# GpSimd weights and adds the second half's gathered expert rows, and the first half's attention is reordered

**Profile.** The page is one execution under the profiler, slowest core; times in us unless marked ns, Lnnn a source line. Parts: engine busy times, 40 slices in busy tenths (PEclk is TensorE's granted clock), DMA queues, the critical chain, the costliest instruction groups (busy, mean ns, idle before and its releaser), DMA issues.

```text
span 664.8 us, 10475 instructions
## 1 busy us (share of the span) xinstructions
PE 532.5 (80%) x3644; PEld 383.4 (58%) x3644; DVE 391.8 (59%) x1100; ACT 237.5 (36%) x424; POOL 231.5 (35%) x279
## 2 busy tenths in 40 slices
PE   4068885658879999989999972435997988999997
PEld 3025443525448999979998962322464534455576
DVE  5937886578845664424776358588245397122366
ACT  0035553125513333333333442114663436423311
POOL 2599986037704037704764057500000003000000
PEclk9569997559969999989999995558999899999999
DMA  7950000001153578858886371100000000000011
GB/s 209 296 173 1 2 1 1 0 17 52 54 166 118 169 222 261 255 171 239 256 268 194 115 301 52 40 0 1 0 1 0 2 0 0 9 9 16 17 32 48
DMA packets 60811, 62.63 MB, mean 94 GB/s; under 512 B 6243, under 2 KB 52323, under 8 KB 60515
## 3 DMA queue, kind: packets, MB, share of 16 engines
q1 hardware_dynamic: 56674, 53.71, 26.5%
q0 software_dynamic: 4096, 8.40, 4.1%
HBM read 43.74 MB, written 18.35 MB: 93 GB/s over the span
## 4 chain that ended last, share of the span: by engine, by line
PE 61%; DVE 22%; POOL 5%; issue 5%; ACT 3%; DMA 3%; SPq 1%; DVEq 0%; POOLq 0%; ACTq 0%
PE bank L1007 8%; PE big L997 7%; PE bank L1183 7%; PE big L1168 7%; PE low L1204 5%; POOL slots_in L461 4%; PE big L843 3%; PE bank L862 3%; PE bank L866 2%; PE low L819 2%; PE low L1155 2%; PE low L791 2%; PE bank L873 2%; DVE x L1533 1%; PE bank L804 1%
## 5 line engine op out<-in xcount | busy, mean ns | idle before, releaser
L1428 DVE SCALAR_TENSOR_TENSOR area_h<-area_h,big 128x1024 f32<-128x1024 f32 x46 | 56.1, 1220 | 67.3 <-ACT area_h L612 66.5
L1007 PE MATMUL bank<-area_w,area_h 128*128 128x128 f32 x736 | 90.6, 277 | 0.8 <-DVE area_h L1428 0.8
L997 PE MATMUL big<-area_w 128*128 128x256 f32 x368 | 90.0, 389 | 1.2 <-ACT area_w L608 1.2
L461 POOL DMA_INDIRECT slots_in<-area_z,pos x64 | 61.6, 962 | 77.6 <-DVE pos L1502 58.7
L612 ACT ACTIVATE area_h<-big 128x1024 f32<-128x1024 f32 x46 | 47.1, 1024 | 114.3 <-PE big L997 114.3
L1007 PEld LDWEIGHTS bank<-area_w,area_h 128*128 128x128 f32 x736 | 86.5, 193 | 1.0 <-DVE area_h L1428 1.0
L997 PEld LDWEIGHTS big<-area_w 128*128 128x128 f32 x368 | 68.3, 196 | 9.6 <-ACT area_w L608 1.8
L1183 PE MATMUL bank<-area_h,w_down 128*128 128x512 f32 x128 | 60.6, 609 | 0.0
L710 ACT ACTIVATE area_h<-big 128x512 f32<-128x512 f32 x64 | 38.0, 597 | 57.3 <-PE big L1168 57.1
L478 POOL TENSOR_SCALAR z<-x,rstd,shift 128x128 f32<-128x128 f32 x16 | 8.1, 516 | 125.8 <-DVEq L1697 87.4
L1380 DVE TENSOR_REDUCE neg_max<-low 128x16 bf16<-128x1024 f32 x32 | 39.1, 1221 | 14.4 <-PE low L819 14.4
(11 more groups left out here) (246 smaller groups left out, 970.5 us busy)
## 6 DMA issues: line engine op xcount, KB each, us to landing
area_w<-in_w SPq DMA_DIRECT2D x46, 512.0 KB, 3.8
slots_in<-zero_e SPq DMA_DIRECT2D x2, 2944.0 KB, 15.2
area_w<-slots_in SPq DMA_DIRECT2D x46, 128.0 KB, 3.8
slots_out<-area_w SPq DMA_DIRECT2D x46, 128.0 KB, 3.7
x<-in_x SPq DMA_DIRECT2D x8, 256.0 KB, 5.0
w_up<-in_w_up SPq DMA_DIRECT2D x1, 2048.0 KB, 7.9
w_down<-in_w_down SPq DMA_DIRECT2D x1, 2048.0 KB, 13.1
out<-x SPq DMA_DIRECT2D x16, 128.0 KB, 1.8
```

The source lines that it names most:

```text
L461: pool.indirect_dma_start(out=slots_in[g], out_offset=bass.IndirectOffsetOnAxis(ap=pos[:, k, t:t + 1], axis=0), in_=z_all[:, t, :], in_off ...
L997: ins = mm(big[u][:, f * SW:(f + 1) * SW], wb[:, r, f * P:(f + 1) * P], xt[:, u, :], start=True, stop=True)
L1007: ins = mm(bank[2 + u][:, t * D:(t + 1) * D], hid0[:, u, f, t * P:(t + 1) * P], wb[:, r, F + f * D:F + (f + 1) * D], start=(f == 0), stop= ...
L1428: dve.scalar_tensor_tensor(hid0[:, u, :, :], hid0[:, u, :, :], 1.0, big[u][:, :].rearrange("p (f n) -> p f n", f=FC), ALU.add, ALU.mult).t ...
```

**Old kernel.**

| what | value |
|---|---|
| median of 3 runs | 664.36 us (662.85 to 664.5) |
| the profiled execution, its own time | 666.63 us |
| its span | 664.8 us |
| TensorE busy, VectorE, ScalarE, GpSimd | 532.5, 391.8, 237.5, 231.5 us |
| share of the chain of waits: PE, DVE, POOL | 61%, 22%, 5% |
| span 395 to 441 us: TensorE busy, granted clock | 11.8 us, 0.50 from 401 on |
| span 431 to 441 us: VectorE busy, GpSimd busy | 9.23 us, 0 us |
| first up products of the fourth layer | 468.41 us, 7.13 us for 16 matmuls |
| statistics and layer norm between the marks of VectorE | 456.56 to 460.45 us |
| last marks' products on TensorE | 466.70 us |

**Task.**

```python
def moe_top2(x, Wg, W1, W2):                      # L0_ffn
    h = x.reshape(-1, d)
    scores, idx = jax.lax.top_k(h @ Wg.T, 2)
    scores = softmax(scores)
    act = silu(einsum('nd,edf->enf', h, W1))
    out = einsum('enf,efd->ned', act, W2)
    return sum(scores[:, :, None] * take_along_axis(out, idx), axis=1)

x = x + tanh(g_xattn[0]) * xattn0(layernorm(x), ctx, ...)   # 16 heads, masked
x = x + tanh(g_ffn[0])   * moe_top2(layernorm(x), ...)      # 8 experts, 2 for each token
x = x + tanh(g_xattn[1]) * xattn1(layernorm(x), ctx, ctx, ...)   # 1 head, 64 keys
x = x + tanh(g_ffn[1])   * expert_choice(layernorm(x), ...) # 8 experts, each takes its 64 best tokens
# x: 16 batches x 256 tokens x 128, float32
```

**Patch.** GpSimd, behind its 32 gathers, multiplies each gathered row by its weight in place, adds the two rows of a tile, and adds the sum to x; VectorE only takes the statistics, for 8 tiles behind marks 4 to 7 and for 8 behind the last mark, and the layer norm of the second half moves from mark 5 to behind the last mark. ScalarE waits for the last blocks' stores before it picks. In the first half's attention TensorE computes the values of chunk 0 before the scores of chunk 3, and of chunk 1 before the weights of chunk 2; VectorE starts chunk 0's addition before chunk 3's maximum.

```diff
--- before.py
+++ after.py
@@ -272,7 +272,7 @@
             pe_k pe_v pe_c consts keys_in vals_in c_in ln1_in bias_in act_in pool_setup masks_ready
             a_keys16 a_keys a_z a_xb a_tz a_zt a_qm a_q16 a_q a_s a_max a_tm a_mt a_p2 a_exp a_av a_on a_pj a_read
             x_done dve pool held_dve held_act held_pe
-            r_z k_zd k_za p_z p_again ln4_in ln3_in ln2_in r_tz r_zt r_lg r_d r_exp
+            r_z k_zd k_za p_z p_mul p_sum p_add p_again ln4_in ln3_in ln2_in r_tz r_zt r_lg r_d r_exp
             b_hot b_rank b_read b_pos xs_clear b_sc0 b_sc1 b_tx b_xt b_up b_tanh b_act b_y b_yr b_add
             c_z c_tz c_zt c_s c_max c_exp c_tp c_pt c_o c_read
             d_pr d_rows d_best d_cols d_z d_hot d_ht d_sel d_xg d_xge
@@ -479,6 +479,18 @@
                                              ALU.mult, ALU.add)
                 ins.then_inc(s["p_again"], 1)
 
+            def weighted(i):
+
+                t = GT[0] + i
+                pool.wait_ge(last_in[i], 32)
+                for k in range(2):
+                    row = y_last[:, 2 * i + k, :]
+                    pool.tensor_scalar(row, row, part[:, k, t:t + 1], None, ALU.mult).then_inc(s["p_mul"], 1)
+                pool.wait_ge(s["p_mul"], 2 * i + 2)
+                pool.tensor_tensor(y_last[:, 2 * i, :], y_last[:, 2 * i, :], y_last[:, 2 * i + 1, :], ALU.add).then_inc(s["p_sum"], 1)
+                pool.wait_ge(s["p_sum"], i + 1)
+                pool.tensor_tensor(x[:, t, :], x[:, t, :], y_last[:, 2 * i, :], ALU.add).then_inc(s["p_add"], 1)
+
             def gather(g):
                 tiles0 = G0[g]
                 for n in range(NB0[g] + NBS[g] - DEEP, NB0[g] + NBS[g]):
@@ -532,6 +544,8 @@
             pool.wait_ge(s["ln3_in"], 1)
             normed_again(range(0, HC), 3, "c_z")
             gather(1)
+            for i in range(GT[1]):
+                weighted(i)
             pool.wait_ge(s["ln4_in"], 2)
             for b in range(HB, B):
                 normed_pair(b)
@@ -752,6 +766,8 @@
                     if i > 0:
                         take(half, i - 1)
 
+            for n in range(NALL - DEEP, NALL):
+                act.wait_ge(kept[n % DEEP], nth(n, n % DEEP))
             picks(0, range(HB + 1))
             experts(0, 0)
             for e in range(E):
@@ -1082,14 +1098,17 @@
             c_tz(3)
             b_down(n + 1, (n + 1) % 2, (n + 1) % DEEP)
             pe.wait_ge(s["pool_setup"], 3 + TPB)
-            for c in range(HC):
-                c_scores(c)
+            c_scores(0)
+            c_scores(1)
             c_weights(0)
+            c_scores(2)
+            c_values(0)
             c_weights(1)
-            for c in range(HC):
+            c_scores(3)
+            c_values(1)
+            for c in range(2, HC):
+                c_weights(c)
                 c_values(c)
-                if c + 2 < HC:
-                    c_weights(c + 2)
 
             def d_route(c):
                 if c >= HC:
@@ -1523,17 +1542,18 @@
             def combine(t):
 
                 for m in (2 * t, 2 * t + 1):
-                    i = m - 2 * GT[0]
-                    if i < 0:
-                        dve.wait_ge(gathered[m % RING], 16 * (m // RING + 1))
-                    else:
-                        dve.wait_ge(last_in[i // 2], 32)
+                    dve.wait_ge(gathered[m % RING], 16 * (m // RING + 1))
                     wait(dve, s["b_add"], m)
-                    rows = yg[:, m % RING, :] if i < 0 else y_last[:, i, :]
-                    dve.scalar_tensor_tensor(x[:, t, :], rows, part[:, m % 2, t:t + 1], x[:, t, :],
+                    dve.scalar_tensor_tensor(x[:, t, :], yg[:, m % RING, :], part[:, m % 2, t:t + 1], x[:, t, :],
                                              ALU.mult, ALU.add).then_inc(s["b_add"], 1)
                 dve.wait_ge(s["b_add"], 2 * t + 2)
                 tile_stats(t, 1)
+
+            def added_stats(tiles):
+
+                for t in tiles:
+                    dve.wait_ge(s["p_add"], t - GT[0] + 1)
+                    tile_stats(t, 1)
 
             def block_work(n):
 
@@ -1613,29 +1633,23 @@
                                             bank[1][rows, 0:2 * S].rearrange("p (n b k h) -> p n b k h", n=2, b=HB, k=FC)[:, :, :, :, i]))
                 link_all()
 
-            first = GT[0]
-            for c in range(HC):
-                c_max(c)
-            for c in range(HC):
+            c_max(0)
+            c_max(1)
+            c_max(2)
+            c_add(0)
+            c_max(3)
+            for c in range(1, HC):
                 c_add(c)
-                combine(first + c)
             layer_norm(4, slice(0, HT))
             dve.sem_inc(s["ln4_in"], 1)
             normalize(4, 0, CT, "k_zd", z_of(0))
             normalize(4, 2 * CT, CT, "k_zd", z_of(2))
-            combine(first + 4)
-            combine(first + 5)
             shifted(0)
-            combine(first + 6)
             gated_tokens(0)
-            combine(first + 7)
             rows_in(0)
             for i in range(CAP // 8):
                 eight_best(i)
-                if i in (1, 3, 5):
-                    combine(first + 8 + i // 2)
             numbers()
-            combine(first + 11)
             slots_in_columns(0)
 
             def column(n, b, k):
@@ -1715,10 +1729,10 @@
 
             for b in range(HB):
                 mark(b, b % 2, free=b >= 2)
-                if 2 <= b < 6:
-                    combine(first + 10 + b)
-                if b == 5:
-                    layer_norm(3, slice(HT, T))
+                if b >= 4:
+                    added_stats(range(HT + 2 * b - 8, HT + 2 * b - 6))
+            added_stats(range(HT + 8, T))
+            layer_norm(3, slice(HT, T))
             for c in range(HC, CHUNKS):
                 normalize(3, CT * c, CT, "c_z", z_of(c))
             for e in range(E):
```

**Outcome.** Change in run time: -1.0%.

| | before | after |
|---|---|---|
| first comparison, median (3 rounds and the profiled runs) | 664.43 us | 657.53 us |
| its ratio | | 0.9897 (95% interval 0.9874 to 0.992) |
| second comparison, median | 663.13 us | 657.27 us |
| its ratio | | 0.9925 (0.9896 to 0.9955) |
| span of the profiled execution | 664.8 us | 656.2 us |

The account below looks back on a forecast made before the run. VectorE's chain was taken as the bound before, GpSimd's tiles after. Transposes 7.5 us earlier, less 2 to 2.5 us for TensorE's clock, gave 664.4 - 5 = 659.4 us, range 655.0 to 665.5.

Parts of the forecast that it names:

- VectorE's path gets about 14 us shorter up to the first up products: Last expert block to second half's attention: without combines on VectorE, first up products start near 454 us, not 468.4.
- the too large first part: Up to the first half's layer norm: four combines fall out and, with the reordering, it comes about 6 us earlier.
- The reordering brings the first half's layer norm sooner by about 1.7 of 6 us: First half's attention: chunk 0 starts some 1.7 us earlier, within the layer norm's gain of about 6 us.
- GpSimd takes 2.2 us a tile, 35 us for 16: After GpSimd's last gather at 426.24: two multiplications, two additions and waits per tile; last one added near 462 us.
- Statistics, layer norm and the first tiles take 5 us more: Between GpSimd's last addition and TensorE's second-half transposes: 5 us, as in the same sequence later.
- The transposes begin 7.5 us sooner: Second half's transposes on TensorE: they begin near 468 us, against 475.54 before.
- The clock gives back 2 to 2.5 us: TensorE idles before the second half's transposes; its clock should drop to 0.5, losing some 2 to 2.5 us.
- The sum is 5 us: Whole kernel: 664.4 - 5 = 659.4 us; faster by over 0.3% at 0.74.
- The strongest rival: GpSimd's tiles take 3 us each, ending at 474; transposes near 480, kernel about 670 us; slower by over 0.3% at 0.13.

Follow-up runs that it names:

- second comparison: The whole change measured once more beside the kernel before: 657.27 us against 663.13, ratio 0.9925 (0.9896 to 0.9955).
- GpSimd's part alone: The change with the first half's attention kept in its old order on TensorE and VectorE, against the kernel before: 658.22 us against 662.99, ratio 0.994.
- the reordering alone: Only the first half's attention reordered, VectorE weighting and adding the gathered rows as before, against the kernel before: 663.64 us against 662.99, ratio 1.0014.

**Why the prediction was right.**

The main cause: weighting and adding on GpSimd take VectorE off the path, so TensorE reaches the second half's transposes with time to spare, and GpSimd's own queue (32 gathers, then 16 tiles at 2.3 us) now sets when they can start. That is 6 to 7 us sooner than before, counted from the second half's first gather. The idle time ahead of them drops TensorE's clock, which gives 2.8 to 3.0 us back. With GpSimd's multiplications left out the kernel took 648.6 us against 663.0 before, and the idle time and the clock's loss were both gone.

- *VectorE's path gets about 14 us shorter up to the first up products.* Right: counted from the second half's first gather they came after 68.2 us and not 82. The parts were 4.1 us up to the first half's layer norm, 4.3 in the routing and the search, and 5.5 in the marks, where 6, 4 and 5 were forecast; the too large first part is the next step's error. What left this path are the combines, of about 1.05 us each, and the layer norm that had stood between the marks.
- *The reordering brings the first half's layer norm sooner by about 1.7 of 6 us.* Wrong. With the whole change that layer norm came 15.7 and 15.2 us after the gather in two traces, against 19.8 and 19.2 before: 4 us sooner. With GpSimd's part alone it came after 15.1, and with the reordering alone after 19.4, so the reordering took nothing off. Chunk 0 was added some 1.4 us sooner, but the last chunk had to wait for TensorE's values, 1.03 us in one trace and 0.58 in the other. The reordering alone measured 1.0014 (0.9992 to 1.0036). The miss had no effect on the sum, as the path had time to spare.
- *GpSimd takes 2.2 us a tile, 35 us for 16.* Nearly right, in part by luck: 37.4 us from the last gather to the last addition, 2.24 us a tile while VectorE waited and up to 2.5 us beside its marks. A pair of multiplications took 1.2 to 1.4 us, against 0.9 to 1.0 supposed; each addition took 0.46 to 0.48, as supposed; and the waits inside a tile took 0.16 us, where 0.3 to 0.4 had been allowed for. Why a multiplication took 0.6 us where GpSimd's multiply and add of the same shape took 0.44 is open.
- *Statistics, layer norm and the first tiles take 5 us more.* Right: 458.95 to 464.03 us.
- *The transposes begin 7.5 us sooner.* Measured 6.1 to 6.8 us. GpSimd's 37.4 us in place of 35 alone would have cost 2.4 us of the 7.5. Most of that did not show, as the forecast had rounded up twice: 426.24 + 35 is 461.2 and was put at 462, and 5 us later, 467, was put at 468.
- *The clock gives back 2 to 2.5 us.* Right in kind, somewhat small for the whole change: the stretch from the transposes to the next layer norm took 37.4 and 37.6 us in two traces of the whole change, 36.7 with GpSimd's part alone, and 34.6 both where the idle time was gone and where it was filled with matmuls. So 2.8, 3.0 and 2.1 us were given back, behind idle times of 6.9, 7.3 and 6.9 us. The granted clock was 1.00 ahead of the idle time and 0.55 in the six busy microseconds behind it. The Trainium skill ("TensorE: Matmul & The Clock Gate", Why this matters for your kernels) warns against idle gaps between bursts of matmuls, as they return the array to half rate. The traces agree, with 1.04 us for eight transposes at the full clock and 2.14 behind the gap.
- *The sum is 5 us.* Measured by the medians 6.9 in the first comparison and 5.9 in the second (5.0 by its ratio), but only 3 to 4 us in the traces (6.1 to 6.8 less 2.8 to 3.0). The mechanism was right, and that the number came so close is partly luck: the forecast won too much ahead of the transposes and gave back a little too little behind them, and spread seems to have filled the difference. The fastest executions in all comparisons, 659.2 us before and 655.9 with the change, are 3.3 us apart, in line with the traces. The rest looks like spread: the gather started between 380.8 and 386.4 us in eight traces, and the part from the last layer norm to the end took 154.8 or 155.7 to 156.0 us. Whether the change favours the shorter of these was not settled; all four traces in which GpSimd adds, and the idle time isn't filled, had the short last part, and one of three in which VectorE adds.

The strongest rival, GpSimd at 3 us a tile because it and VectorE slow each other, did not happen. They do slow each other, as the last section shows, but on GpSimd only by a tenth: 2.24 us a tile became 2.4 to 2.5.

The Trainium skill ("GPSIMD Engine Reference", Performance versus the Vector engine) puts a two-input addition at twice VectorE's time, 4,497 ns for 2,048 float32 elements. This kernel's 128x2048 addition took 4,509 ns on GpSimd, so the trace agrees on that time; no run has VectorE do the same addition. For 128 elements an addition on GpSimd took 0.46 us and a multiplication 0.6, where VectorE's fused multiply and add took 0.36. So what makes a tile dear on GpSimd is that two fused operations became four, each of them slower; the waits between them are 0.16 us of the 2.24.

**What to carry to other kernels.**

Work that moves to an idle engine is worth only the time until that engine becomes the bound: add up the queue that stands ahead of it there, and compare its end with the moment at which the consumer asks. Here 14 us came off VectorE's path and fewer than 7 of them counted. If the consumer is TensorE, an idle stretch can cost more than its length: here 6.9 us of it cost 2.1 to 3.0 us more, as the work behind it ran near half the clock for some microseconds. And a reordering that brings a stage's first result forward need not bring its last one forward: here the first chunk came 1.4 us sooner, and waits for gathered rows or for TensorE's values took that back.

**What the runs showed of the hardware.**

Some operations of VectorE and GpSimd take longer when both engines work. VectorE's second mark (four comparisons, a product, a fused operation), before the change with GpSimd idle:

```profile
442.98 0.87 DVE L1649 TENSOR_SCALAR area_w<-token,slots 128x256 f16<-128x256 f16 x4
443.76 0.28 DVE L1658 TENSOR_SCALAR area_m<-area_z 128x256 f16<-128x256 f32 x1
444.08 0.43 DVE L1659 SCALAR_TENSOR_TENSOR area_m<-area_z,area_m 128x256 f16<-128x256 f32 x1
```

A later mark of the whole change, beside GpSimd's multiplications and additions:

```profile
435.78 1.01 DVE L1663 TENSOR_SCALAR area_w<-token,slots 128x256 f16<-128x256 f16 x4
436.71 0.38 DVE L1672 TENSOR_SCALAR area_m<-area_z 128x256 f16<-128x256 f32 x1
437.13 0.64 DVE L1673 SCALAR_TENSOR_TENSOR area_m<-area_z,area_m 128x256 f16<-128x256 f32 x1
```

The fused operation went from 0.43 to 0.64 us, the product from 0.28 to 0.38. The kernel without GpSimd's multiplications shows both levels in one trace, as its GpSimd ended at 437.01 us in the midst of VectorE's marks. The four comparisons and the fused operation, beside GpSimd's additions and behind them:

```profile
435.12 0.56 DVE L1669 SCALAR_TENSOR_TENSOR area_m<-area_z,area_m 128x256 f16<-128x256 f32 x1
435.61 1.48 DVE L1659 TENSOR_SCALAR area_w<-token,slots 128x256 f16<-128x256 f16 x4
...
437.32 0.43 DVE L1669 SCALAR_TENSOR_TENSOR area_m<-area_z,area_m 128x256 f16<-128x256 f32 x1
437.67 0.87 DVE L1659 TENSOR_SCALAR area_w<-token,slots 128x256 f16<-128x256 f16 x4
```

GpSimd's pair of multiplications, in turn, in the kernel after: first while VectorE ran its search, then beside the marks.

```profile
426.08 1.18 POOL L488 TENSOR_SCALAR area_w<-area_w,part 128x128 f32<-128x128 f32 x2
...
430.80 1.39 POOL L488 TENSOR_SCALAR area_w<-area_w,part 128x128 f32<-128x128 f32 x2
```

Not every VectorE operation does this: the pairs took 1.18 to 1.20 us beside the search for the eight best, and 1.29 to 1.39 beside the marks.

The same idle gap does not always cost the same. After the last layer norm TensorE stands 3.9 us in every trace. In the 7.1 us of work behind it the mean granted clock was 0.76 in each of the five traces whose last part took 154.8 us, and 0.58 to 0.63 in the three where it took 155.7 to 156.0. In these three the clock had also fallen sooner: the mean granted in the gap itself was 0.80 to 0.88, against 0.99 to 1.00 in the five. About one microsecond of the spread between executions comes from there.
